# Graph attention over 200,000 edges: queries kept in fp32 instead of three bf16 parts

### What is the reference?

```python
h = relu(layernorm(x))
for l in range(2):
    Q, K, V, Ee = h @ wq, h @ wk, h @ wv, edge_attr @ we       # heads: 4 x 16
    s = sum(K[src] * Q[dst] * Ee, over 16) / 4
    score = exp(clip(s, -5, 5))
    attn = segment_sum(V[src] * score, dst) / (segment_sum(score, dst) + 1e-6)
    h1 = layer_norm(h + attn @ wo + bo)
    h = layer_norm(h1 + relu(h1 @ w1 + b1) @ w2 + b2)
out = x + h
```

### What does the change do?

The query tables, the window of queries and the turned one-hot become fp32, a query is stored once instead of as three parts, and the spreading is one fp32 matmul for each tile instead of three bf16 ones. VectorE's splitting and its places in the schedule are gone, in the first stage (four steps for each half of a chunk) and in layer 0. The query store follows the K-V store directly, from the same staged tile, so the next staging waits for both; in the first stage GpSimd also waits for the query stores. The fallback path, not taken with these inputs, is changed in the same way.

```diff
-        q_table = [nc.dram_tensor(f"q_table{l}", (Q_ROWS, 3 * D), BF16).ap() for l in range(L)]
+        q_table = [nc.dram_tensor(f"q_table{l}", (Q_ROWS, D), F32).ap() for l in range(L)]
-        q_win = sb("q_win", [WIN, 2, 3 * D], BF16)
+        q_win = sb("q_win", [WIN, 2, D])
-        onehot_t = sb("onehot_t", [WIN, 2, TILES, P], BF16)
+        onehot_t = sb("onehot_t", [WIN, 2, TILES, P])
...
-                for half, (w0, w) in enumerate(HALVES):
-                    sp.wait_ge(c_split_ready, done(2 * c + half))
-                    sp.dma_start(window_rows(q_table[0], c * CH + w0, w), c_split[:, w0:w0 + w])\
+                    sp.dma_start(window_rows(q_table[0], c * CH + w0, w), c_kvq[:, w0:w0 + w, 2 * D:3 * D])\
                         .then_inc(c_q_stored[half], 16)
...
             def wait_kv_table(l):
                 if l == 0:
-                    for stored in c_kv_stored:
+                    for stored in (*c_kv_stored, *c_q_stored):
...
                 for t in range(TILES):
-                    for k in range(3):
-                        last = pe.matmul(q_bank[:, t, :], onehot_t[:, s % 2, t, :], q_win[:, s % 2, k * D:(k + 1) * D],
-                                         start=(k == 0), stop=(k == 2))
+                    last = pe.matmul(q_bank[:, t, :], onehot_t[:, s % 2, t, :], q_win[:, s % 2, :], start=True, stop=True)
...
-            def store_kv(l, j, m, w):
+            def store_kvq(l, j, m, w):
                 act.wait_ge(kvq_projected, done(m))
-                act.wait_ge(q_split_ready, done(m - 1))
                 act.wait_ge(kv_stored, 16 * (m + 1))
+                act.wait_ge(q_stored, 16 * (m + 1))
...
-            def store_q(l, j, m, w):
-                act.wait_ge(q_split_ready, done(m))
-                act.dma_start(window_rows(q_table[l + 1], j * PAIR, w), q_split[:, 0:w]).then_inc(q_stored, 16)
+                act.dma_start(window_rows(q_table[l + 1], j * PAIR, w), kvq[:, 0:w, 2 * D:3 * D]).then_inc(q_stored, 16)
...
             def stage_chunk(c):
                 for half, (w0, w) in enumerate(HALVES):
-                    act.wait_ge(c_split_ready, done(2 * (c - 1) + half))
                     act.wait_ge(c_kv_stored[half], 16 * (c + 1))
+                    act.wait_ge(c_q_stored[half], 16 * (c + 1))
...
-            def norm_chunk(c, fill):
+            def norm_chunk(c):
                 def step(k, ins):
                     ins.then_inc(c_step, 1)
-                    fill(k)
                     dve.wait_ge(c_step, c * CHUNK_STEPS + (k + CREDIT + 1))
...
-            norm_and_split(1, second_half=False)
-            with dve.Fori(2, CHUNKS) as c:
-                norm_and_split(c, second_half=True)
-            split_half(CHUNKS - 2, 1)
+            with dve.Fori(1, CHUNKS) as c:
+                norm_chunk(c)
...
             v.tensor_copy(flag[:], nt_bank[0:1, 0:1]).then_inc(flag_ready, 1)
-            split_half(CHUNKS - 1, 0)
-            split_half(CHUNKS - 1, 1)
             dve.wait_ge(weights_loaded, 16 * 12)
...
-                                if third:
-                                    split_q(q, wq, steps_at(SPLIT_BY, s, gap))
```

More of the change, by code:

```diff
@@ L144, in gnn @@
         kvq = sb("kvq", [P, QUAD, 3 * D])
-        q_rest = sb("q_rest", [P, QUAD, D])
-        q_split = sb("q_split", [P, QUAD, 3 * D], BF16)
         c_h = sb("c_h", [P, CH, D])
         c_h_t = sb("c_h_t", [2 * D, CH // 2 * P])
-        c_split = sb("c_split", [P, CH, 3 * D], BF16)
         c_kvq = kv[:].rearrange("p s t c -> p (s t c)")[:, 0:CH * 3 * D].rearrange("p (w c) -> p w c", w=CH)
-        c_rest = attr[:].rearrange("p s e -> p (s e)")[:, 0:CH * D].rearrange("p (w c) -> p w c", w=CH)
         c_cen = sb("c_cen", [P, CH, D])
@@ L192, in gnn @@
         g_kv = sb("g_kv", [P, 2 * D])
-        g_q3 = sb("g_q3", [P, 3 * D], BF16)
         g_q = sb("g_q", [P, D])
@@ L248, in gnn @@
         c_kvq_ready = sem("c_kvq_ready")
-        c_split_step = sem("c_split_step")
-        c_split_ready = sem("c_split_ready")
         c_kv_stored = [sem(f"c_kv_stored{k}") for k in range(2)]
@@ L291, in gnn @@
         kvq_staged = sem("kvq_staged")
-        q_split_ready = sem("q_split_ready")
         divide_step = sem("divide_step")
@@ L295, in gnn @@
         norm2_step = sem("norm2_step")
-        split_step = sem("split_step")
         sp_passed = sem("sp_passed")
@@ L317, in gnn @@
         NORM_STEPS = 1 + 4 + RSQRT_STEPS + 3 + 1
-        SPLIT_STEPS = 3
         CHUNK_STEPS = 3 + RSQRT_STEPS
-        G_STEPS = 11
+        G_STEPS = 9
         block = ctx.enter_context(nc.Block())
@@ L351, in _ @@
             for l in range(L):
-                sp.dma_start(q_table[l][NP_:Q_ROWS, :], zeros[:, 0:3 * D // 2].bitcast(BF16)).then_inc(q_pad_zeroed, 16)
+                sp.dma_start(q_table[l][NP_:Q_ROWS, :], zeros[:, 0:D]).then_inc(q_pad_zeroed, 16)
             sp.wait_ge(q_pad_zeroed, 16 * L)
@@ L476, in _ @@
                     wait_kv_table(l)
[L477 to L480, removed]
+                    if l > 0:
                         pool.wait_ge(q_stored, 16 * (l * ITEMS + 1))
@@ L491, in _ @@
                         nc.gpsimd.indirect_dma_start(
-                            out=g_q3[:], out_offset=None, in_=q_table[l][:, :],
+                            out=g_q[:], out_offset=None, in_=q_table[l][:, :],
                             in_offset=bass.IndirectOffsetOnAxis(ap=g_dst[:, 0:1], axis=0)).then_inc(g_gathered[l], 16)
@@ L699, in _ @@
                 act.sem_inc(done_by_act, CREDIT)
-            act.sem_inc(kv_stored, 16)
-            act.sem_inc(sums_written, 16)
+            for stored in (kv_stored, q_stored, sums_written):
+                act.sem_inc(stored, 16)
             def copy_attn_t(m, w):
@@ L811, in _, with one_pass @@
                 for l in range(L):
-                    def one_pass(i, edges=True, first=True, second=True, third=True, start=False, w=PAIR):
+                    def one_pass(i, edges=True, first=True, second=True, start=False, w=PAIR):
                         m = l * ITEMS + i - LAG
-                        b, q = m - 1, m - 2
+                        b = m - 1
                         wb = PAIR if first else w
-                        wq = PAIR if second else w
                         for s in range(RING):
@@ L824, in one_pass @@
                                 copy_h1_t(b, wb)
-                            if third and s == 1 and l + 1 < L:
-                                store_q(l, i - LAG - 2, q, wq)
                             if first and s == 1:
@@ L840, in one_pass @@
                                 if l + 1 < L:
-                                    store_kv(l, i - LAG - 1, b, wb)
+                                    store_kvq(l, i - LAG - 1, b, wb)
                                 else:
                                     store_out(i - LAG - 1, b, wb)
[L845 to L849, removed]
+                    one_pass(0, first=False, second=False, start=True)
+                    one_pass(1, first=False, second=False)
+                    one_pass(2, second=False)
+                    with act.Fori(LAG + 1, ITERS) as i:
                         one_pass(i)
@@ L852, in _ @@
                     one_pass(ITERS + 1, edges=False, first=False, w=QUAD)
-                    one_pass(ITERS + 2, edges=False, first=False, second=False, w=QUAD)
                 act.wait_ge(sums_written, 16 * (L * GROUPS + 1))
@@ L867, in one_item @@
                             copy_h2_t(m, w)
-                            store_kv(l, j, m, w)
-                            store_q(l, j, m, w)
+                            store_kvq(l, j, m, w)
                         else:
@@ L884, in _ @@
                                 clip_ready, msg_ready, attn_ready, attn_used, h1_ready,
-                                h2_ready, q_split_ready, divide_step, norm1_step, norm2_step, split_step, c_step, c_centered, c_h_ready, c_split_step,
-                                c_split_ready):
+                                h2_ready, divide_step, norm1_step, norm2_step, c_step, c_centered, c_h_ready):
                 dve.sem_inc(done_by_dve, CREDIT)
-            for stored in (q_stored, *c_q_stored):
-                dve.sem_inc(stored, 16)
             def spread(a, w):
@@ L935, in norm_chunk @@
                     .then_inc(c_centered, 1)
-                fill(1)
                 dve.sem_inc(c_step, 1)
@@ L945, in norm_chunk @@
                     .then_inc(c_h_ready, 1)
[L947 to L980, removed]
             dve.wait_ge(x_loaded[0], 16)
-            norm_chunk(0, lambda k: None)
+            norm_chunk(0)
             dve.wait_ge(x_loaded[1], 16)
-            norm_and_split(1, second_half=False)
-            with dve.Fori(2, CHUNKS) as c:
-                norm_and_split(c, second_half=True)
-            split_half(CHUNKS - 2, 1)
+            with dve.Fori(1, CHUNKS) as c:
+                norm_chunk(c)
             cs = [3]
@@ L1100, in second_norm @@
```

(23 more changed lines are left out.)

### Where does the old version spend its time?

How to read it: one execution, slowest core, us unless ns; L and a number is a source line. 1 busy time by engine, 2 the same in 40 slices (tenths; PEclk the granted TensorE clock), 3 DMA queues, 4 the chain that set the end, 5 groups by cost and what they waited for, 6 DMA issues and landing times.

```text
span 4137.9 us, 86114 instructions
## 1 busy us (share of the span) xinstructions
PE 2627.3 (63%) x24555; PEld 2456.7 (59%) x24555; DVE 2503.6 (61%) x8830; ACT 1008.5 (24%) x2034; POOL 2985.3 (72%) x3139
## 2 busy tenths in 40 slices
PE   5566767676766666666745656566666666565655
PEld 3565666565656566666635556565656556565654
DVE  7366666666666666666644665666666566656655
ACT  4122222222222222222212222222222222222221
POOL 1777777777777777777737777777777777777773
PEclk8667675767676766676657676766666676767666
DMA  6333333333333333333333333333333333333331
GB/s 177 118 91 87 93 87 95 90 90 91 89 93 86 95 90 90 90 91 93 83 93 83 89 83 90 88 86 89 84 89 83 90 88 86 87 85 89 83 92 44
DMA packets 322162, 374.33 MB, mean 90 GB/s; under 512 B 188513, under 2 KB 220386, under 8 KB 321986
## 3 DMA queue, kind: packets, MB, share of 16 engines
q0 software_dynamic: 100032, 205.07, 18.3%
q1 hardware_dynamic: 150914, 145.68, 12.7%
q10 hardware_dynamic: 71168, 23.01, 2.2%
HBM read 332.18 MB, written 41.28 MB: 90 GB/s over the span
## 4 chain that ended last, share of the span: by engine, by line
POOL 72%; issue 23%; DVE 2%; PE 1%; POOLq 1%; ACT 0%; DMA 0%; DVEq 0%; ACTq 0%
POOL kv L462 72%; POOLq L460 0%; POOLq L458 0%; PE e_bank L615 0%; PE hid_bank L536 0%; DVE c_h L944 0%; PE q_bank L615 0%; DMA kv<-kv_table,src_slot 0%; DVE rstd L921 0%; DVE ssq L920 0%; PE acc_bank L596 0%; DVE ssq L918 0%; PE e_bank L541 0%; PE no_bank L523 0%; PE hid_bank L615 0%
## 5 line engine op out<-in xcount | busy, mean ns | idle before, releaser
L462 POOL DMA_INDIRECT kv<-kv_table,src_slot x3126 | 2981.4, 954 | 1100.2 <-issue 1009.6
L575 PE MATMUL e_bank<-we_sb,attr 128*128 128x128 f32 x3136 | 761.9, 420 | 1409.0 <-DVE prod L1129 1399.3
L575 PEld LDWEIGHTS e_bank<-we_sb,attr 128*128 128x128 f32 x3136 | 660.9, 311 | 1463.8 <-issue 1453.4
L1129 DVE TENSOR_TENSOR prod<-kv,e_bank 128x512 f32<-128x512 f32 x392 | 269.4, 687 | 1285.0 <-DMA kv<-kv_table,src_slot 1285.0
L596 PE MATMUL acc_bank<-msg,onehot_f 128*80 128x68 f32 x6272 | 824.9, 317 | 1.4 <-ACT onehot_f L753 1.4
L596 PEld LDWEIGHTS acc_bank<-msg,onehot_f 128*80 128x80 f32 x6272 | 798.7, 232 | 1.7 <-ACT onehot_f L753 1.7
L747 ACT ACTIVATE msg<-clip 128x32 f32<-128x32 f32 x392 | 89.9, 229 | 1752.8 <-DVE clip L1144 1752.8
L585 PEld LDWEIGHTS q_bank<-q_win,onehot_t 80*128 80x128 bf16 x9408 | 413.6, 113 | 55.6 <-issue 55.4
L585 PE MATMUL q_bank<-q_win,onehot_t 80*128 80x64 bf16 x9408 | 435.7, 213 | 0.0
L742 ACT COPY onehot_t<-t_bank 80x1024 bf16<-80x1024 bf16 x393 | 394.4, 1004 | 142.7 <-PE t_bank L568 103.0
L753 ACT CAST onehot_f<-onehot 128x640 f32<-128x640 bf16 x392 | 284.1, 725 | 426.4 <-issue 405.8
(11 more groups left out here) (131 smaller groups left out, 2344.8 us busy)
## 6 DMA issues: line engine op xcount, KB each, us to landing
attr<-in_edge_attr_t SPq DMA_DIRECT2D x392, 256.0 KB, 2.8
kv<-kv_table,src_slot POOLq DMA_INDIRECT x3126
q_win<-q_table SPq DMA_DIRECT2D x392, 30.0 KB
sums<-carry ACTq DMA_DIRECT2D x392, 21.2 KB
sums<-zeros SPq DMA_DIRECT2D x8, 850.0 KB, 6.8
nsum<-sums SPq DMA_DIRECT2D x94, 68.0 KB, 2.2
kv_table<-kvq ACTq DMA_DIRECT2D x47, 128.0 KB
q_table<-q_split ACTq DMA_DIRECT2D x47, 96.0 KB
```

Source lines behind the costliest of these rows:

```text
L462: nc.gpsimd.indirect_dma_start(out=kv[:, s, t, :], out_offset=None, in_=kv_table[l][:, :], in_offset=bass.IndirectOffsetOnAxis(ap=src_slot ...
L575: last = pe.matmul(e_bank[:, t::TILES // 2, :], attr[:, s, t * P:(t + 1) * P], we_sb[:, l, :], start=True, stop=True)
L1129: v.tensor_tensor(prod[:], kv[:, s, :, 0:D], e_bank[:], ALU.mult).then_inc(key_used, 1)
```

### What were the times without the change?

| | |
|---|---|
| median of the runs | 4133.85 us |
| the profiled execution's own time | 4139.78 us |
| its span in the profile | 4137.9 us |
| TensorE clock granted, mean | 0.687 of full speed |
| busy: TensorE matmuls / weight loads | 2627.3 us (63%) / 2456.7 us (59%) |
| busy: VectorE | 2503.6 us (61%) |
| busy: ScalarE | 1008.5 us (24%) |
| busy: GpSimd | 2985.3 us (72%) |
| chain that ended last | GpSimd's gathers 72%, issue 23%, VectorE 2%, TensorE 1% |
| GpSimd's idle time between gathers | 1009.6 us, by issue |
| GpSimd's wait before the first gather | 90.6 us, for VectorE's first source indices |

### What happened to the run time?

The edit hardly moved the run time (-0.44%).

The changed kernel takes 4115.76 us (median of five runs, 4114.37 to 4118.18) against 4133.91 us for the kernel before (five runs, 4132.61 to 4135.43): a ratio of 0.9956, with a 95% interval of 0.9944 to 0.9968, so 18 us less, give or take 5. The span of the profiled execution is 4115.1 us; the one of before was 4137.9 us, in an execution about 6 us above its median, so the two traces lie 4.6 us further apart than the medians.

What follows compares the result with a forecast made beforehand. GpSimd's gathers of K and V rows, 72% of the chain, were taken to bound the kernel. 4133.9 - 16 (first stage) - 3 (layer 0) + 3 (drains) gave about 4118 us; predicted 4117 us, 8 times in 10 between 4107 and 4127.

Steps and rivals of the forecast that it cites:

- a leftover split: First stage: the split left over from chunk 5, 1.8 us before the table check, goes too.
- the last 4.2 us: First stage, last two halves between flag and first gather: 2 counted, because GpSimd now also waits for the last query store.
- the 16 us: Before the first gather: 12 from six chunks, 1.8 from chunk 5's split, 2 from the last two halves; together 16 us.
- Absorbed, as forecast: Steady loop: fp32 spread takes 2 to 3.5 us, 1 to 3 us more a group, absorbed in TensorE's idle time.
- The strongest rival: Gather loop: 4 us spread and slower clock make TensorE pace at 10.3 us a group, about 4235 us; slower overall 0.07.
- The drain term: Where a layer drains, one spread may lie bare: 1 to 2 us a layer, 3 us more in all.
- The layer-0 term: Layer 0's gathers, 2 in 400 slower than layer 1's, about 6 us; 3 come back if VectorE's query casts cause it.

### Why was the prediction right?

The forecast was 4117 us, from 4107 to 4127, and 4115.8 us was measured. Its sum had three terms: 16 us less before the first gather, 3 us less from the pace of the gathers in layer 0, and 3 us more where the layers drain. The first was nearly the whole of it and is shown. The other two were both too large, with opposite signs, and it was luck that they cancelled.

**The main cause is the first stage.** The prediction said that VectorE's splitting of the queries, filled in between the steps of the first stage's normalizations, pushed those steps apart by 2.1 us a chunk, and that ScalarE would keep the shorter pace. A chunk went from 10.46 to 8.25 us. The last normalized chunk came 12.2 us earlier (12 were forecast), and the flag of the index check 13.9 us earlier, where 12 and the 1.8 us of a leftover split were forecast. The splits after the flag gave 3.4 us more at VectorE's first source indices, which came 17.3 us earlier. With the splits put back into the first stage alone, and the fp32 tables, stores and matmuls kept, the kernel took 4132.4 us, 16.7 more than the changed kernel, and was level with the kernel before (ratio 0.9999). So these splits, not the smaller stores, are what the time was.

**Two errors inside that stage offset each other.** Five of the six steps from one normalized chunk to the next gained 2.2 to 2.7 us, more than the forecast, and one gained 0.3 us only (10.55 to 10.29). There ScalarE waited 2.46 us for a query store to land, a wait that the prediction left out of the chunk loop. The profiles of three other fp32 kernels without these splits show it too: 2.5 to 3.0 us of waiting, and a step of 9.0 to 11.1 us. That ScalarE, with 8.2 us of work a chunk, would set the new pace doesn't hold either. In the last 8.25 us step it was busy for 6.66 us. VectorE's own chain of steps, 6.53 us of work, small gaps and one wait of 1.02 us for ScalarE's square, sets that pace.

**The new wait is real, but its price was put too high.** The first gather now also waits for the last query store, and only 2 of the last 4.2 us were booked for that reason. In the profiled execution the gather came 3.9 us after the indices instead of 1.2, and 14.6 us of the 17.3 were left. But in two other fp32 kernels, one with layer 0's splits put back and one with the spread doubled, the store was last by 0.4 to 0.5 us only, and with that wait taken out the kernel took 4115.6 us, the same within the scatter. So the deduction of about 2 us isn't borne out, and the 16 us came out as 16.7.

**Absorbed, as forecast.** The fp32 spread of a group takes 16 passes: their loads take 3.5 us where the granted clock is 0.50 and 1.9 us where it is 1.00, against 0.76 to 1.5 us for the 24 bf16 ones. In the mean it is 2.4 us of matmul time a group (958.2 over 392) instead of 1.1, within the 2 to 3.5 us that the prediction estimated. TensorE's busy time grew by 390 us, to 7.7 us a group, and the gathers did not get slower. Two windows in layer 0, before and then after (busy time and count of TensorE, its loads, VectorE, ScalarE and GpSimd, then the clock, DMA share and GB/s):

```profile
1000.00:1500.00 500.00, 332.36 (x3132) 310.57 (x3131) 308.53 (x1120) 127.00 (x261) 379.14 (x397) 0.69 0.34 90
```

```profile
1000.00:1500.00 500.00, 376.84 (x2736) 358.71 (x2735) 304.19 (x1088) 127.75 (x261) 378.73 (x399) 0.73 0.33 90
```

The strongest rival was that TensorE's work would grow to 10.3 us a group and set the pace, at 4235 us. With every spreading matmul issued twice TensorE is busy for 90% of the span, 9.4 us a group, and the kernel still takes 4115.4 us. The margin was wider than the prediction made it; no run goes past 10 us a group, so what happens there isn't shown.

**The drain term failed.** The step "one spread may lie bare: 1 to 2 us a layer, 3 in all" was wrong by about all of it. After the last gather of layer 0 the timeline of the changed kernel has these rows, and the kernel before the ones under them:

```profile
2046.30 3.61 PE L569 MATMUL q_bank<-q_win,onehot_t 80*128 80x64 f32 x16
...
2048.48 0.68 DVE L1051 TENSOR_TENSOR prod<-kv,e_bank 128x512 f32<-128x512 f32 x1
...
2049.95 0.69 DVE L1056 TENSOR_TENSOR prod<-prod,q_bank 128x512 f32<-128x512 f32 x1
```

```profile
2067.52 0.86 PE L585 MATMUL q_bank<-q_win,onehot_t 80*128 80x64 bf16 x24
...
2070.15 0.68 DVE L1129 TENSOR_TENSOR prod<-kv,e_bank 128x512 f32<-128x512 f32 x1
...
2071.80 0.69 DVE L1134 TENSOR_TENSOR prod<-prod,q_bank 128x512 f32<-128x512 f32 x1 [0.29 <-issue]
```

The last gather starts at 2042.41 us after and at 2064.08 us before. The product with the keys comes 6.07 us later in both, and the product with the queries 7.54 us later after and 7.72 us before. The spread ends at 2049.91 us, and VectorE is busy with other steps until 2049.84 us, so even at 3.6 us hardly 0.1 us of it lies bare. The two drains together take 110.5 us before and 111.9 us after, 109.9, 110.3 and 110.9 us in three other kernels with the single fp32 spread, and 111.9 us with it doubled. The mean of the four with the single fp32 spread is 110.7 us, 0.2 us above before, which is less than their scatter.

**The layer-0 term was too large.** The prediction read "2 in 400" slower gathers off one profile, called it 6 us, and gave half to VectorE's query casts. The working is off: 2 in 400 of 1563 gathers at 1.25 us would be 9.8 us, while layer 0 was 5.8 us longer than layer 1 in that profile. With the splits of layer 0 alone put back the kernel took 4117.0 us, 1.2 more than without, and the runs of the two overlap. The profile before was one of an execution 6 us above the median, and its layer 1 was slow as well. What made up the rest of the 5.8 us isn't settled.

By the medians, 16.7 us for the first stage's splits and 1.2 us for layer 0's make 17.9 of the 18.2 us, as close as the scatter lets one say.

### What carries over to other kernels?

A steady loop bound by one engine's issue hides the work of the others, but the stages before it are run once and bare. There, small steps filled between the steps of a dependent chain are mostly paid for: two halves of a split kept VectorE busy for 2.9 us more in a chunk (9.44 against 6.53 us) and cost 2.2 us. So look at each stage's own pace before counting busy time, and look for waits that a change adds there. Where the gathers may run three groups ahead, idle time of another engine is slack: TensorE went from 63% to 90% busy at no cost. No run here has a shallower ring, so how much of that is the ring's doing is argued and not shown. A difference of half a per cent between two stretches of one profile is not a term of a sum until it shows in a second profile.

### What did the runs show of the hardware?

The granted clock was higher in the kernels that kept TensorE busier. Its mean over the span was 0.687 before (TensorE busy for 63%), 0.705 after (73%) and 0.738 with the spread doubled (90%); in layer 0, between 1500 and 2000 us, it was 0.68, 0.75 and 0.76. So the added passes are partly paid by the clock: doubling the spread's 958 us of matmul time added 666 us to TensorE's busy time. The loads of a group's 16 fp32 passes took 3.53 us in a stretch at 0.50, which is 1.2 GHz, and 1.86 us in one at 1.00, which is 2.4 GHz. The Trainium skill has the two levels, 1.2 GHz for an array that has been idle and 2.4 GHz for a busy one ("TensorE: Matmul & The Clock Gate", "Part 1: The HAM clock gate (the "warmup" mystery)"); the trace agrees with both levels.

An fp32 weight load of 80 x 128 costs far more than a bf16 one of the same shape: 232 ns against 113 ns in the mean of the two groups on the pages. Back to back at a granted clock of 1.00 it is about 116 ns (16 in 1.86 us) against 32 ns (24 in 0.76 us). The Trainium skill says that the fast weight load is for 128 weights and a type other than fp32 ("TensorE: Matmul & The Clock Gate", "Weight-path perf modes — Fast Weight Load (FWL) and DoubleRow"). No run here changes the type alone, so the rows agree with it and don't prove it.

Gathers are a little longer beside some VectorE instructions: 0.94 us alone and 1.02 to 1.13 us beside the last step of a split, a subtraction. In the kernel before, 38 of the 42 such steps between 300 and 2000 us lay beside a gather of more than 0.97 us. The Trainium skill says that GpSimd shares its SBUF interfaces with VectorE, with contention where an instruction has two SBUF inputs, as this subtraction has ("GPSIMD Engine Reference", "8. Key points"). It adds up to little: 168 of layer 0's 1563 gathers were that long before, 155 with only layer 0's splits put back, and 132 to 146 in the four fp32 kernels without them there. At about 0.1 us for each more, the splits put back cost some 1 to 2 us (an estimate), but layer 1, where no kernel splits, has from 113 to 148 such gathers, so this isn't clear of the scatter.
